# Cross-attention with a routed FFN on one core: x of the third block is loaded earlier, and five unread products join the first column score slots

## What was changed

SP issues `load_x(2)` in step -2, between the store of the queries of block 0 and the query-side fills of `stack[0]`; `load_ctx(2)` follows the fills of `stack[1]`, and step -1 loads neither. PE makes one unread fp32 product after the column scores in each of the slots 0 to 4 of step 0.

```diff
-WARM = dict(begin=20, keys=28, rows=20, slot=2, tail=4)
+WARM = dict(begin=20, keys=28, rows=20, slot=2, start=1, tail=4)
+STARTING = 5
 ...
             for q in STEPS:
-                if q > -2 and on(q + 3):
+                if q > -1 and on(q + 3):
                     load_x(q + 3)
                     load_ctx(q + 3)
 ...
                 if q == -2:
-                    for side in (1, 0):
-                        unstack(0, side)
-                        restack(0, (side,))
+                    unstack(0, 1)
+                    restack(0, (1,))
+                    unstack(0, 0)
+                    load_x(2)
+                    restack(0, (0,))
                     sp.wait_ge(stacked[0], 16 * STACK_DMAS)
                     restack(1)
+                    load_ctx(2)
 ...
                     if 0 <= q < NB:
                         col_scores(q * SLOTS + u)
+                    if q == 0 and u < STARTING and not fill_at(q, u):
+                        keep_warm(pv_bank, WARM["start"])
                     if row_slot(q, u) is not None:
                         row_scores(row_slot(q, u))
```

## The program it belongs to

```python
x = x + xattn(layernorm(x), ctx, ctx, wq, bq, wk, bk, wv, bv, wo, bo)   # 32 sequences of 256 tokens, D = 256, 16 heads of 16
x = x + ffn(layernorm(x), Wg, W1, b1, A1, B1, W2, b2, ...)              # 8 experts, each token goes to its best 2, LoRA rank 16
```

## The kernel as it stood

| | |
|---|---|
| timed runs | 1326.26 us median of 3 (1322.18 to 1329.2) |
| profiled execution: its own time, and its span | 1327.1 us; no other time is recorded for it beside the span |
| mean granted PE clock over it | 0.984 of full |
| busy: PE, DVE, ACT, POOL | 1266.5, 1048.7, 849.1, 529.2 us |
| the steps -2 and -1 | 0 to about 60.7 us |
| the steps 0 to 15 and the FFN | from about 60.7 us on |

### Profiler output for the unedited kernel

One profiled execution on the slowest core, in us unless ns is written; L12 is line 12 of the kernel. 1 busy time (PEld: TensorE's weight loads), 2 busy tenths in 40 slices (PEclk: granted clock), 3 DMA queues, 4 the chain that ended last, 5 costly groups with the idle time before them and its releaser, 6 DMA issues.

```text
span 1327.1 us, 35250 instructions
## 1 busy us (share of the span) xinstructions
PE 1266.5 (95%) x12010; PEld 983.1 (74%) x12010; DVE 1048.7 (79%) x3011; ACT 849.1 (64%) x1767; POOL 529.2 (40%) x710
## 2 busy tenths in 40 slices
PE   8899999999999999999988789999999999999997
PEld 6566666766666666667556578888888888888886
DVE  4769999999999999999776767767776767777665
ACT  5267777787777777777675555555555555555554
POOL 6212334444433444344214734434344444434444
PEclk9989999999999999999999999999999999999998
DMA  6668557566575575664554455444444544434343
GB/s 200 130 172 191 112 146 165 127 155 136 140 164 129 145 152 131 153 141 113 98 168 129 106 121 103 81 86 96 85 95 90 97 79 93 73 63 61 61 65 56
DMA packets 108050, 156.35 MB, mean 118 GB/s; under 512 B 16697, under 2 KB 89705, under 8 KB 103785
## 3 DMA queue, kind: packets, MB, share of 16 engines
q1 hardware_dynamic: 82018, 119.28, 37.6%
q0 software_dynamic: 25872, 35.01, 15.8%
HBM read 87.10 MB, written 66.51 MB: 116 GB/s over the span
## 4 chain that ended last, share of the span: by engine, by line
PE 85%; issue 4%; DMA 3%; DVE 3%; ACT 3%; POOL 1%; SPq 0%; another core or an unknown queue 0%; ACTq 0%; POOLq 0%; DVEq 0%
PE pv_bank L816 10%; PE st_bank L800 9%; PE bank L80 8%; PE bank L82 8%; PE bank L81 8%; PE s_bank L785 8%; PE s_bank L80 4%; PE s_bank L82 4%; PE s_bank L81 4%; PE bank L706 3%; PE st_bank L1548 2%; PE pv_bank L80 2%; PE pv_bank L82 2%; PE pv_bank L81 2%; PE st_bank L81 2%
## 5 line engine op out<-in xcount | busy, mean ns | idle before, releaser
L1040 DVE TENSOR_REDUCE maxes<-s_bank 128x2 f32<-128x512 f32 x512 | 346.1, 685 | 64.2 <-PE s_bank L785 58.0
L896 ACT ACTIVATE expo<-st_bank 128x512 f32<-128x512 f32 x512 | 301.1, 598 | 69.2 <-PE st_bank L800 67.3
L1526 POOL DMA_INDIRECT out_y<-y_out,f_token x136 | 212.5, 1562 | 25.4 <-issue 13.8
L785 PE MATMUL s_bank<-stack 65*128 65x256 bf16 x1024 | 198.5, 275 | 7.3 <-DVE maxes L1040 5.5
L800 PE MATMUL st_bank<-stack 67*128 67x256 bf16 x1024 | 198.8, 276 | 4.8 <-ACT expo L896 3.4
L1525 POOL TENSOR_TENSOR f_hold<-ones 128x1 f32<-128x1 f32 x136 | 64.6, 475 | 304.2 <-ACT y_out L1686 304.2
L80 PE MATMUL s_bank<-xt_hi,stack 128*128 128x256 bf16 x584 | 160.6, 275 | 12.9 <-issue 10.5
L1733 DVE SCALAR_TENSOR_TENSOR vals<-s_bank,b,vals 128x256 f32<-128x256 f32 x146 | 70.6, 484 | 116.3 <-ACT vals L1651 104.0
L1686 ACT ACTIVATE y_out<-y_sum,gate 128x256 f32<-128x256 f32 x136 | 61.9, 503 | 155.0 <-DVE y_sum L1797 142.0
L81 PE MATMUL s_bank<-xt_hi,stack 128*128 128x256 bf16 x584 | 160.4, 275 | 0.0
L82 PE MATMUL s_bank<-xt_lo,stack 128*128 128x256 bf16 x584 | 160.3, 275 | 0.0
(11 more groups left out here) (232 smaller groups left out, 3070.6 us busy)
## 6 DMA issues: line engine op xcount, KB each, us to landing
stack<-qk_scratch SPq DMA_DIRECT2D x256, 128.0 KB, 4.7
rows<-expert_rows SPq DMA_DIRECT2D x64, 260.0 KB
qk_scratch<-qk SPq DMA_DIRECT2D x32, 512.0 KB
x<-in_x SPq DMA_DIRECT2D x16, 512.0 KB, 7.7
ctx_in<-in_ctx SPq DMA_DIRECT2D x16, 512.0 KB
out_y<-x SPq DMA_DIRECT2D x32, 256.0 KB
expo<-in_w_units SPq DMA_DIRECT2D x18, 256.0 KB
x<-in_w_units SPq DMA_DIRECT2D x18, 256.0 KB
```

The source lines that it names most:

```text
L785: ins = pe.matmul(s_bank[r % 2][:, n, :], stack[k][0:ROW_K, 0, h0 + n, a * P:(a + 1) * P], stack[k][0:ROW_K, 1, h0 + n, :], start=True, st ...
L896: act.activation(expo[:, s % E_RING], st_bank[s % 2][:], ACT.Exp, scale=SCALE).then_inc(exp_done, 1)
L1040: dve.tensor_reduce(maxes[:, t, h0:h0 + 2], s_bank[r % 2][:], AX_X, ALU.max).then_inc(max_done, 1)
L1526: pool.indirect_dma_start(out=dram["y"], out_offset=bass.IndirectOffsetOnAxis(ap=token[:, a:a + 1], axis=0), in_=y_out[:, a, :], in_offset ...
```

## Timing with the edit

New time over old: 0.9929, so faster.

The changed kernel takes 1316.7 us (median of 7 runs, 1313.9 to 1320.41), the kernel before 1326.26. The ratio is 0.9929 with a 95% interval of 0.9909 to 0.9949: 9.6 us faster, the size that was forecast.

The account below looks back on a forecast made before the run. PE, busy 95% of the span, was taken to bound the kernel. Gains of 4.7 (step -1) and 4.9 (step 0), 9.6 us off 1327.1, gave 1317.5, and 1316.7 with the median 0.8 lower; range 1312.5 to 1323.

Parts of the forecast that it names:

- Place A: Step -1, where DVE waits for x of block 2 and PE then runs at half clock; gain 4.7 us.
- The wait of 3.60: Step -1: DVE's 3.60 us wait for x of block 2 goes if x lands before 40.70.
- The half clock behind it: Step -1, after the wait for x: the chain from 46.96 to 50.96 returns to full clock, worth 1.59 us.
- The lateness of the fills: Query-side fills queued behind 512 KB of x make the first row scores late; price taken as 0.5 us.
- The fourth rival: Slower: x delays the query fills 3.9 us, PE idles, then half clock; about 1328.8 us, chance 0.05.
- Place B: First slots of step 0: unread products keep the clock up where it fell to 0.50 for 13.40 us; gain 4.9.
- the ceiling of 6.9: Step 0: most that full clock could gain, PE's unbroken 13.75 us from 64.02 to 77.77 taking half.
- the wait for the keys: Step 0: keys of slot 7 wait for POOL's ct_lo, PE arriving about 0.6 us before; 0.6 off the gain.
- The products cost: Step 0: the last two of the five unread products lie on PE; 0.4 us off the gain.
- The 1.0 us for ACT's waits behind the turns: Step 0: ACT's own waits behind the turns of block 2 remain; 1.0 us off the gain.
- The second and third rival: Second (0.08): late fills and DVE hold step 0, about 1320.3; third (0.06): a later transfer waits, lead lost, about 1326.
- The first rival: Step 0: the clock falls despite the products, only the early x wins; 1321.6 to 1323.8 us, chance 0.15.

Follow-up runs that it names:

- stall_filled: Kernel before, x still late, with fifteen unread products ahead of the row scores that wait behind x in step -1; 1322.93 us, ratio 0.9979.
- x_only: Kernel before with the early load of x but without the five unread products; 1317.48 us, ratio 0.9938.
- products_only: Kernel before with the five unread products in step 0, x loaded where it was; 1323.47 us, ratio 0.9977.
- changed_again: The changed kernel run once more without edits, on the same chip as the second run of x alone; 1316.91 us.
- x_and_ctx_early: Changed kernel with ctx of block 2 also loaded early, behind x and ahead of the query-side fills; 1318.47 us, ratio 0.9940.
- x_after_fills: Changed kernel with x loaded right behind the four query-side fills instead of ahead of them; 1317.65 us, ratio 0.9935.
- products_two: Changed kernel with two unread products in each of the five slots instead of one; 1320.2 us, ratio 0.9942.
- products_three_slots: Changed kernel with the unread products in slots 0 to 2 alone; 1317.12 us, ratio 0.9935.
- merge_products: Changed kernel with two unread products ahead of each of six LoRA merges in the last attention step; 1316.1 us, ratio 0.9927.
- x_only_again: Kernel before with the early load of x alone, without the products, run once more on another chip; 1320.19 us.

## Review

### Why the prediction was right, and where it was not

**The sum.** 9.6 us were forecast, 9.6 measured in the runs, 10.44 us between the two profiles up to the fourteenth exponential (81.01 - 70.57; of it 5.12 at the first exponential and 5.32 behind it, where the forecast had 4.7 and 4.9). One step of it was loose: the profile's time was set equal to its span. The time and the span of a run, where both are listed, lie about 1.8 us apart (1316.12 and 1314.3 for the changed kernel's profile), so the profile of before stands for about 1328.9, 2.6 us above the median and not 0.8. Both the start of the sum and the step to the median were off by the same 1.8, and they cancel. A reading at the start was wrong too: the clock row has one low digit near the start and one at the end, not two near the start and more around the middle. The places came from the stretches, so nothing hung on it.

**Place A in the profile.** The wait of 3.60 went whole. The half clock behind it was worth 1.59 by the rows of before; the stretch became 1.61 us shorter, and stall_filled shows this term by itself. The lateness of the fills was put at 0.5 and measured 0.13. The rule of ring order from the Trainium skill (DMA: Bandwidth & Descriptors, section "Queues, rings and completion order") gave about 1 us by itself. The runs agree with the rule, in that 1 MB in front made the first row scores 1.15 us late and x behind the fills did not delay them. But with 512 KB in front most of the data moved in time that had been idle: x landed 1.4 us after the first fill was issued at 26.95, and the row scores still came only 0.13 us later. The fourth rival, slower through this queue, is thereby out; what it described, an idle PE ahead of the row scores and half clock behind it, came with 1 MB.

**Place B in the profile.** Of the three terms taken off the ceiling of 6.9, the wait for the keys was 0.51 instead of 0.6. The products cost 0.20 instead of 0.4. The 1.0 us for ACT's waits behind the turns did not show: the chain has none. 6.9 - 0.5 - 0.2 = 6.2 would still be 0.9 above the measured 5.3, and the starts of PE's products show why: the ceiling was too high. From the scores of slot 4 to those of slot 11 PE takes 13.71 us before (63.90 to 77.61) and 8.21 in the changed kernel (58.95 to 67.16), so 5.50 are gained where halving would give 6.86. Of the 1.35 between them the product of slot 4 and the gap ahead of the keys take 0.22 and 0.67 by starts (without the product the stretch is no shorter, 8.20 us in x_only, since the keys wait for POOL). The rest lies in pieces that do not halve, such as the sixteen value products, 1.00 us instead of 1.87, twice, and the scores beside them. Ahead of slot 4 the products cost 0.18, nearly all of their 0.20. That the sum came to 4.9, near 5.3, was luck: a term of 1.0 that is not there stood for losses of about that size.

**The step that failed: one profile's half clock stood for all executions.** The prediction took 4.7 for the move and 4.9 for the products, and the two profiles, with 5.12 and 5.32, bear it out. By the averages of the runs (in brackets 95% of resamplings) the move is worth 1326.3 - 1318.9 = 7.4 us (5.6 to 9.2) without the products and 1323.4 - 1317.1 = 6.3 (4.7 to 7.9) with them; the products are worth 3.1 (1.4 to 4.9) with x late and 1.8 (0.3 to 3.5) with x early. The time at half clock goes the same way. With x late and the products in, it averages 32.0 us, against 23.7 with x early: 8.3 us more, where the profile of before showed some 3.4 (46.96 to 50.42). In the profile of products_only the fall behind the wait is 6.8 us long. Not all of it is paid for, since X is there only 0.45 us longer than before; half of the 8.3 and the wait would make 7.7, more than the 6.3 measured. With x early, leaving the products out costs 4.4 us of half clock on average (28.1 against 23.7; -0.1 to 9.2) and not the 13.4 of the profile: the two profiles of x alone have 0 and 6.8 us there. So the move was put too low and the products too high, and that the sum came out to the tenth is luck.

The second and third rival are out: no other wait came up in X or Y, and the lead reaches the end. The first rival, that the clock falls at B all the same, did not show in any of the eight profiles with the products (changed, changed_again, products_only, x_and_ctx_early, x_after_fills, products_two, products_three_slots, merge_products). Of the five without them it fell in four: both of before, stall_filled, and one of the two of x alone. With x early that is one of two against none of seven, which by itself shows little.

**Short waits and the clock.** The rule that long idle gaps throttle PE (the Trainium skill, TensorE: Matmul & The Clock Gate, section "HAM oscillation — how this bites in real kernels") had been set aside on the row of B, and rightly: the falls in step 0 follow short waits. In x_only_again PE has no gap longer than 0.71 us from its first row scores to the fall. What the same page of the Trainium skill says in "What's actually happening", that the activity monitor runs freely and does not start anew with the kernel, fits that the same kernel falls once and not the next time; no run here shows that this is the reason.

### What to carry to other kernels

A load that an in-order engine will need goes where the queue is idle, and the row to look at is the DMA share just behind the transfer that it is put behind; half a megabyte fitted in two idle microseconds and one megabyte did not. A half-clock stretch in one profile is one draw: before pricing it, look at the clock of several executions, and judge an edit that is to keep the clock up by the spread and mean of many runs. A gain that comes out right in sum is not yet understood; each part alone, run often enough, showed a different split, and the worth of the products with x early rests on the runs of one chip.

### What the runs showed of the hardware that was not expected

The same instructions can keep or lose the clock: x alone ran 60 to 65 us at 1.00 in one profile and at 0.50 in the next, on another chip, with X the same within 0.1 us. PE's gaps on the way there are the same too: 0.43, 0.71, 0.26 and 0.62 us in the first, 0.42, 0.71, 0.26 and 0.62 in the second are all that are longer than 0.25 between the first row scores and the fall. In the one profile of x_and_ctx_early a wait of PE of 1.86 us after a long run of unread products was followed by a stretch at 0.50 (35 to 40 us); waits of 0.29 to 0.62 us at the same place in the other profiles were not.
